# Two hidden-state stores moved behind unit loads, and eight weight blocks summed by VectorE alone, in a fused router and feed-forward kernel

**Profiler page.** One profiled execution on the slowest core, in us unless ns is written; L12 is line 12 of the kernel. 1 busy time (PEld: TensorE's weight loads), 2 busy tenths in 40 slices (PEclk: granted clock), 3 DMA queues, 4 the chain that ended last, 5 costly groups with the idle time before them and its releaser, 6 DMA issues.

```text
span 1426.5 us, 17720 instructions
## 1 busy us (share of the span) xinstructions
PE 1415.2 (99%) x6262; PEld 1173.3 (82%) x6262; DVE 839.7 (59%) x1338; ACT 504.2 (35%) x776; POOL 339.5 (24%) x378
## 2 busy tenths in 40 slices
PE   9999999999999999999999999999999999999998
PEld 8888888888877888888888888888888888888886
DVE  7978868767888878676855324233264522424225
ACT  4456645445554444445432112111133211111112
POOL 0016000144113300000141522406134061431533
PEclk9999999999999999999999999999999999999999
DMA  6957484757899979786663211203125131220312
GB/s 199 310 194 238 161 266 182 258 199 248 281 255 288 299 257 295 254 260 228 207 204 108 61 33 24 49 16 66 22 89 158 35 68 21 47 42 6 65 22 34
DMA packets 157703, 215.68 MB, mean 151 GB/s; under 512 B 46560, under 2 KB 68576, under 8 KB 157632
## 3 DMA queue, kind: packets, MB, share of 16 engines
q1 hardware_dynamic: 142752, 186.71, 40.6%
q0 software_dynamic: 14880, 28.07, 9.2%
HBM read 131.19 MB, written 85.75 MB: 152 GB/s over the span
## 4 chain that ended last, share of the span: by engine, by line
PE 97%; DVE 1%; issue 1%; POOL 0%; DMA 0%; POOLq 0%; DVEq 0%
PE bank L2025 24%; PE bank L2049 24%; PE bank L1990 21%; PE bank L1953 20%; PE bank L1881 6%; PE bank L2045 1%; PE bank L1858 0%; PE bank L1864 0%; POOL out L800 0%; DVE rows L1316 0%; DMA out<-res,tab 0%; POOL out L803 0%; DVE res L1780 0%; DVE vb L1385 0%; DVE vt L1367 0%
## 5 line engine op out<-in xcount | busy, mean ns | idle before, releaser
L783 POOL DMA_INDIRECT rows_e<-xf_scratch,soft x144 | 142.7, 991 | 611.6 <-DVE xe_lo L1627 248.1
L1754 DVE CAST h_hi<-hf 128x512 fp32r<-128x512 f32 (+1 forms) x128 | 57.2, 447 | 386.4 <-ACT hf L1108 351.2
L1990 PE MATMUL bank<-hl,w_hi 128*128 128x512 f32 x896 | 277.3, 391 | 4.8 <-issue 4.8
L1108 ACT ACTIVATE hf<-bank,b 128x512 f32<-128x512 f32 (+1 forms) x128 | 87.4, 683 | 547.4 <-PE bank L2025 476.5
L1953 PE MATMUL bank<-xw,w_hi 128*128 128x512 f32 x896 | 276.1, 389 | 0.2 <-DVE vb L1385 0.2
L1990 PEld LDWEIGHTS bank<-hl,w_hi 128*128 128x128 f32 x896 | 168.8, 189 | 40.5 <-issue 5.2
L2025 PE MATMUL bank<-xe_lo,w_hi 128*128 128x512 f32 (+1 forms) x512 | 197.7, 386 | 0.0
L2025 PE MATMUL bank<-xe_hi,w_hi 128*128 128x512 f32 (+1 forms) x512 | 197.6, 386 | 0.0
L1953 PEld LDWEIGHTS bank<-xw,w_hi 128*128 128x128 f32 x896 | 168.1, 188 | 35.6 <-DVE vb L1385 0.7
L2025 PE MATMUL bank<-xe_hi,w_lo 128*128 128x512 f32 (+1 forms) x512 | 196.0, 386 | 0.0
L2049 PE MATMUL bank<-w_lo,h_hi 128*128 128x512 f32 x496 | 193.0, 389 | 0.0
(11 more groups left out here) (231 smaller groups left out, 1720.5 us busy)
## 6 DMA issues: line engine op xcount, KB each, us to landing
hin<-hidden_scratch SPq DMA_DIRECT2D x112, 512.0 KB, 4.8
hidden_scratch<-vb SPq DMA_DIRECT2D x80, 512.0 KB, 3.9
hidden_scratch<-vt SPq DMA_DIRECT2D x32, 512.0 KB, 3.3
stage<-w_pack SPq DMA_DIRECT2D x64, 256.0 KB, 2.9
ring<-x_cols SPq DMA_DIRECT2D x32, 256.0 KB, 4.7
xf_scratch<-xo SPq DMA_DIRECT2D x32, 256.0 KB, 4.2
rows<-xf_scratch SPq DMA_DIRECT2D x16, 512.0 KB, 7.2
aux<-w_pack SPq DMA_DIRECT2D x16, 512.0 KB, 5.2
```

The lines of the kernel that those rows point to most:

```text
L783: pool.indirect_dma_start(rows_e[:, c % JN, :], None, xf_dram, bass.IndirectOffsetOnAxis(tab_rows[:, c:c + 1], 0)).then_inc(rows_gathered, ...
L1108: nc.scalar.activation(hf[:, j % 2, 0:width(u)], hidden_bank(j, first and e > 0)[:, 0:width(u)], ACT.Relu, bias=b1[:, 1 + e, j:j + 1]).the ...
L1754: nc.vector.tensor_copy(h_hi[:, buf, 0:filled_n], hf[:, j % 2, 0:filled_n]).then_inc(hh_ready, 4)
L1990: last = nc.tensor.matmul(bank[p][:], w[:, DOWN_W[c], i, part], hl[:, n % HL, h, :], start=(i == 0 and q == 0), stop=(i == PAIRS - 1 and q ...
```

**Old kernel.**

| | before |
|---|---|
| median of 3 runs | 1428.82 us |
| lowest, highest | 1427.72, 1429.56 us |
| the profiled execution | 1428.28 us, span 1426.5 us |
| TensorE matmul busy | 1415.2 us (99%) |
| VectorE busy | 839.7 us (59%) |
| ScalarE busy | 504.2 us (35%) |
| GpSimd busy | 339.5 us (24%) |
| granted clock, whole span | 0.998 |
| chain that ended last | PE 97%, DVE 1%, issue 1% |
| from issue to landing, median | `hin` loads 4.8 us, stores of `vb` 3.9 us |

**Reference program.**

```python
ys = cond / sqrt(512)                                   # (2, 512)
d = rsqrt(einsum('bi,io->bo', ys * ys, weight * weight) + 1e-8)
xf = einsum('bsi,io->bso', x * ys[:, None, :], weight) * d[:, None, :]
xf = xf.reshape(4096, 512)
top1 = argmax(softmax(xf @ gate_w.T), -1)
h = relu(einsum('end,edh->enh', masked_by_top1(xf), w1) + b1[:, None, :])
routing = (einsum('enh,ehd->end', h, w2) + b2[:, None, :]).sum(0)
shared = relu(xf @ sw1 + sb1) @ sw2 + sb2
out = x + (routing + shared).reshape(2, 2048, 512)
```

**Change tried.** Two parts. The sync engine issues the store of T3 of the last up group (`keep_t3`) behind the loads n = 8 and 9 of the down half, and that of T4' (`keep_t4`) behind load n = 10; both stood ahead of load 8. `n` counts loads of two units, so load 8 brings units 16 and 17; T3 and T4' are units 30, 31 and 46, 47 of the last block. The sums of weight blocks 2 to 7 go from GpSimd to VectorE, which makes two blocks' sums near the start of each of the first three up groups (`RAW_JOBS`).

```diff
                     if not last:
                         sp.wait_ge(up_kept, 8 * u + 8)
                         keep(vb21[:], s, g, 3).then_inc(b21_out, DMA)
-            keep_t3(GROUPS * BLOCKS - 1)
...
                         n = UNITS // 2 * s + 4 * c + i
                         if n >= LOADS + 4:
                             hidden_load(n)
+                        if n == LOADS + 5:
+                            keep_t3(GROUPS * BLOCKS - 1)
+                        if n == LOADS + 6:
+                            keep_t4(GROUPS * BLOCKS - 1)
                         if n == UNITS // 2 * BLOCKS - 1:
                             weight_halves(4, STAGE + 4)
-                    if s == 0 and c == 1:
-                        keep_t4(GROUPS * BLOCKS - 1)
...
-            def raw_sums(n):
-
-                raw, out_n = raw_of(n), sums_of(n)
-                a11, a21, a12, a22 = (raw[:, i, :] for i in range(4))
-                pool.wait_ge(raw_in[n], 2 * DMA)
-                pool.wait_ge(sums_made, 4 * n)
-                nc.gpsimd.tensor_tensor(out_n[:, 1, :], a11, a21, ALU.subtract).then_inc(sums_made, 1)
-                nc.gpsimd.tensor_tensor(a21, a21, a22, ALU.add).then_inc(sums_made, 1)
-                pool.wait_ge(sums_made, 4 * SUMMED[n] + 2)
-                nc.gpsimd.tensor_tensor(out_n[:, 0, :], a21, a11, ALU.subtract).then_inc(sums_made, 1)
-                pool.wait_ge(sums_made, 4 * SUMMED[n] + 3)
-                nc.gpsimd.tensor_tensor(out_n[:, 2, :], a12, out_n[:, 0, :], ALU.subtract).then_inc(sums_made, 1)
-
-            for n in range(2, PAIRS):
-                raw_sums(n)
...
                 for n in jobs:
-                    if n >= PAIRS:
-                        raw_sums(n)
+                    raw_sums(n)
```

**Predicted.** TensorE was taken to bound the kernel; removing its 4.76 us gap and 1.6 us clock deficit, together 6.4 us, gave 1428.8 - 6.4 = 1422.4 us. The prediction was 1422.6 us, range 1421.0 to 1425.5.

**Effect.** About level: a run takes 0.47% less time than it did.

| | before | after |
|---|---|---|
| median of 5 runs each | 1428.51 us | 1421.75 us |
| lowest, highest | 1427.29, 1429.56 us | 1421.07, 1422.55 us |
| the profiled execution | 1428.28 us, span 1426.5 us | 1422.55 us, span 1420.0 us |
| TensorE idle in the span | 11.3 us | 6.6 us |
| VectorE, GpSimd busy | 839.7, 339.5 us | 846.7, 312.8 us |

The ratio of after to before is 0.9953, with a 95% interval of 0.9939 to 0.9967: 6.8 us less by the medians. The spans of the two profiled executions differ by 6.5 us.

The account below looks back on a forecast made before the run.

Parts of the forecast that it names:

- The load's new time: Sync engine's queue: load 8 goes about 8 us earlier, near 416, and lands before TensorE wants unit 16, near 426.
- The gap: TensorE's idle time before the matmul at 430.60 us, claimed to be removed: 4.76 us.
- The clock: TensorE's clock deficit from 410 to 450 us, 0.04 of 40 us, taken to follow the gap and be removed: 1.6 us.
- The cost of the sums on VectorE: Third up group: about 3.4 us more VectorE work, T4' near 148, low part ending near 156; no stall or a few tenths.
- The way to the other side: Early loads land late beside stores, gap stays, VectorE's 3.4 us shows in full: 1432.2 us; slower by over 0.2%: 0.04.

**Why the prediction was right.**

The prediction gave 1422.6 us (1421.0 to 1425.5), and the changed kernel took 1421.75 us against 1428.51 us.

**The main cause.** The sync engine issued a load of the down half behind two stores of the up half, and behind the waits for their data. The load went out at 424.49 us, TensorE ran out of units at 425.8, idled 4.76 us, and then ran for a while at a lower clock. With the stores behind the loads, the load went out at 415.61 and TensorE no longer idled there. Nothing needs the two stores soon: by the kernel's text they hold units 38, 39 and 54, 55 of the last block (30, 31 and 46, 47, which the section on the change gives, are those of b21 and b22), and the load that was held back is of the first block. With only this part of the change the kernel took 1420.95 us, a ratio of 0.9944 (0.9927 to 0.9960); with only the other part 1429.39 us, a ratio of 1.0004 (0.9995 to 1.0014).

**The load's new time: right.** The prediction put the issue of the held load near 416 us and its landing before 426. It was issued at 415.61, and its units were cast at 422.02, 6.4 us later. That is slower than the 4.7 us of before, but nearly 4 us ahead of the need. Why it is slower was not tested; a store had gone out at 415.01, and the units of the load before it were cast only from 419.00.

**The gap: right.** The prediction counted TensorE's idle time of 4.76 us as removed, and all of it was.

**The clock: right.** The prediction took 1.6 us from a mean of 0.96 over 40 us. In slices of 2 us the kernel before shows (stretch, us, busy time of PE, PEld, DVE, ACT and POOL with the number of records, PE clock, DMA share, GB/s):

```profile
430.00:432.00 2.00, 1.40 (x3) 1.16 (x4) 2.00 (x4) 1.43 (x3) 0.00 (x0) 0.62 1.04 387
432.00:434.00 2.00, 2.00 (x6) 1.59 (x5) 2.00 (x4) 1.14 (x2) 0.00 (x0) 0.53 1.22 124
434.00:436.00 2.00, 2.00 (x10) 1.64 (x9) 1.84 (x5) 0.69 (x2) 0.40 (x1) 1.00 1.02 341
```

The deficit is 2 x 0.38 + 2 x 0.47 = 1.7 us, slightly too much, as 0.6 us of the first slice was idle; the first two slices hold part of each level, 1.2 and 2.4 GHz. The matmuls themselves give 1.6 us: the eight from 430.60 to 434.04 us took 3.44 us, and at 0.227 us each it would be 1.82. So the size was right, with some luck, as the rounding of 0.96 alone is 0.2 us either way. After the change the clock is 1.00 in the whole stretch from 410 to 450 us. Gap and clock are 6.4 us of the 6.5 us between the spans; the rest is that a gap is counted only from the end of a record of 0.39 us, where the next matmul would have started after 0.227. The clock is the term that a reader of waits alone would miss: the chain and the waits show 4.8 us only. The Trainium skill, in "TensorE: Matmul & The Clock Gate", What's actually happening, says that the gate has two settings, full and half. The rows agree: no slice read here lies under 0.50, and those between 0.50 and 1.00 stand where the clock changed.

**The cost of the sums on VectorE: right.** The prediction put the cost at 3.4 us in the third up group, T4' near 148 us, and the last low part's end near 156. The eight sums took 3.15 us (144.47 to 147.62; each overlaps the next a little), T4' started at 147.62, and the low part ended at 155.56. TensorE wanted that block near 156.5 by the estimate (its fourth group starts at 155.1, the second block 1.36 us later), so about 0.9 us of slack was left. Four adds had waited for TensorE before and now found their banks full; their idle time took up 2 us of the delay. VectorE is only 7.0 us busier although 24 sums at that pace are 9.5 us: others of its operations became shorter with GpSimd silent. The subtraction of 128x1024 that makes a block's low part, first before, then after:

```profile
128.73 1.49 DVE L1300 TENSOR_TENSOR w_lo<-w_new,w_hi 128x1024 fp32r<-128x1024 f32 x1
```
```profile
128.71 1.22 DVE L1285 TENSOR_TENSOR w_lo<-w_new,w_hi 128x1024 fp32r<-128x1024 f32 x1
```

The Trainium skill, "GPSIMD Engine Reference", Specifications, says that GpSimd shares its SBUF interfaces with VectorE and that they contend where VectorE has two SBUF inputs; the two durations agree, and neither is on the path.

**The way to the other side** did not come. It was that the early loads land late beside the stores, so that the gap stays (1432.2 us). The runs show that this danger is real: with T3's store left ahead of the load and only T4' moved, the load was issued 3.2 us earlier than before (counted from a store that both kernels issue near 404.5 us), but its units were cast only 7.0 us after that, against 4.7; the gap shrank to 3.9 us only, and the kernel took 1426.9 us. With T3's store moved behind as well and only the wait for T3 kept, it took 1424.2 us. The change escapes: its load leads the need by 10 us, more than the longest of these times, 7.0 us.

**What the reasoning left out** was the split between the two effects of a store ahead of a load. It explained the late load by the order and the waits alone. With both waits kept and both stores moved behind, the kernel took 1427.1 us: the waits keep 6.2 of the 7.9 us that lie between before (1428.8) and the stores moved alone (1420.95). The other 1.7 us go with the stores themselves, by the medians. The one trace, in which the load's units were cast 1.7 us earlier, is no proof of that size: 0.84 us of it is that VectorE had T4' made earlier, after an earlier landing in which the edit has no part, 0.40 us the issue of a store, and 0.45 us a shorter time from issue to cast (4.2 us instead of 4.7). Why the bytes of T3's store cost 3 us where it stood right ahead of three loads, and those of T4' little before, was not settled: it rests on one trace each.

**What to carry to other kernels.**

A queue that issues in program order passes each semaphore wait, and the bytes of each store, on to everything behind it: look for a transfer whose own condition was met long before its issue, and move behind it what nobody needs soon. Price a gap of TensorE by the matmuls missing from its stretch, since the lower clock that can follow it is in no list of waits. Work given to an engine that is not the bottleneck is priced by its idle time between the deadlines of the stage, not by its share of busy time.

**What the runs showed of the hardware.**

- The lower clock after a gap differs from trace to trace. Counted from the starts of the matmuls against one in 0.227 us, it cost 1.6 us after 4.8 us idle (before), 1.7 us after 3.9 us (T4' moved alone), and 2.8 us after 5.4 us (sums alone), with a clock of 0.50 to 0.52 from 430 to 436 us in the last.
- After 3.0 us idle (both waits kept) the granted clock stayed at 1.00 in the profiled execution, but that one is the exception. Its clock over the whole span was 1.000; in the nine other executions of that kernel it was 0.997 or 0.998, as in all 25 of the kernel before. In the nine executions without the gap (five of the changed kernel, four with only the stores moved) it was 0.999 or 1.000. How long the others idled is not known.
- A kernel with the gap also scatters more: 1427.2 to 1431.7 us in 25 runs before, 1425.4 to 1428.8 us in 10 runs with T4' moved alone, but 1421.07 to 1422.55 us in 5 runs after and 1420.81 to 1421.58 us in 4 with only the stores moved.
- The time from issue to cast of one 512 KB load was 4.0, 4.2, 4.7, 4.9, 6.4, 6.6 and 7.0 us in the seven traces. It was longest (7.0 us) with a store of 512 KB right ahead, and 6.4 and 6.6 us where the load went out early. A median landing time of the page (4.8 us) is no price for a load in a crowded stretch.
